# Writing a 19-step loop of a graph-convolution, scan and LSTM kernel out in full, and loading C rows for GpSimd by broadcast from a scratch tensor

**Profile.** The page is one execution under the profiler, slowest core; times in us unless marked ns, Lnnn a source line. Parts: engine busy times, 40 slices in busy tenths (PEclk is TensorE's granted clock), DMA queues, the critical chain, the costliest instruction groups (busy, mean ns, idle before and its releaser), DMA issues.

```text
span 1686.2 us, 21143 instructions
## 1 busy us (share of the span) xinstructions
PE 1551.6 (92%) x5282; PEld 797.4 (47%) x5282; DVE 1463.6 (87%) x1668; ACT 1002.9 (59%) x2093; POOL 1051.1 (62%) x490
## 2 busy tenths in 40 slices
PE   6999999999899989999999999999987678999994
PEld 2444434444344434343444444344432226999993
DVE  8406999999899999999999999899998995557998
ACT  2254666667575747575766666575757554555552
POOL 4024978787777869787878787878776851001221
PEclk9999999999999999999999999999998899999997
DMA  8977756666567666666667666666620202000002
GB/s 310 345 251 244 251 204 237 219 222 226 199 226 234 210 223 218 223 232 207 218 224 237 202 234 216 208 230 213 229 75 0 94 6 106 0 0 0 0 0 100
DMA packets 52073, 298.31 MB, mean 177 GB/s; under 512 B 5522, under 2 KB 5522, under 8 KB 19092
## 3 DMA queue, kind: packets, MB, share of 16 engines
q1 hardware_dynamic: 49680, 293.30, 50.9%
q10 hardware_dynamic: 2308, 4.20, 0.6%
HBM read 285.68 MB, written 11.80 MB: 176 GB/s over the span
## 4 chain that ended last, share of the span: by engine, by line
PE 38%; DVE 29%; issue 14%; ACT 3%; DVEq 2%; POOL 1%; ACTq 0%; POOLq 0%
PE bank L514 20%; DVE work L1118 15%; PE bank L441 7%; DVE work L1068 5%; PE bank L446 3%; PE bank L543 3%; PE bank L559 3%; DVE work L1141 2%; DVE work L1076 2%; PE bank L550 1%; PE bank L552 1%; DVE work L1172 1%; POOL work L918 1%; DVE work L1177 1%; PE bank L485 1%
## 5 line engine op out<-in xcount | busy, mean ns | idle before, releaser
L514 PE MATMUL bank<-ring,xh 128*128 128x512 f32 x2048 | 960.5, 595 | 14.9 <-DVE xh L1006 14.9
L1118 DVE TENSOR_TENSOR_SCAN work<-bank,hstate,work 128x512 f32<-128x512 f32 x512 | 627.5, 1266 | 16.4 <-ACT bank L768 11.1
L903 POOL TENSOR_TENSOR work<-work 128x1024 f32<-128x1024 f32 x210 | 501.8, 2390 | 212.0 <-DVE work L1076 204.0
L514 PEld LDWEIGHTS bank<-ring,xh 128*128 128x128 f32 x2048 | 390.6, 191 | 462.8 <-issue 436.4
L768 ACT ACTIVATE bank<-work,a_neg 128x512 f32<-128x512 f32 x512 | 344.9, 686 | 305.9 <-DVE work L1118 304.3
L1068 DVE TENSOR_TENSOR work<-work,bank 128x1024 f32<-128x1024 f32 x256 | 309.7, 1215 | 39.7 <-issue 16.2
L1076 DVE TENSOR_TENSOR work<-work,bank 128x1024 f32<-128x1024 f32 x182 | 216.2, 1194 | 0.0
L446 PE MATMUL bank<-bc_parts,sel 96*128 96x512 bf16 x512 | 193.9, 388 | 23.4 <-DVE work L1068 17.8
L441 PE MATMUL bank<-work,w_sb 128*128 128x512 f32 (+2 forms) x352 | 181.2, 611 | 36.5 <-ACT work L758 19.1
L968 POOL TENSOR_TENSOR work<-work 128x256 f32 x32 | 28.5, 892 | 237.5 <-ACT work L807 237.5
L863 POOL TENSOR_TENSOR work<-work 128x1024 f32<-128x1024 f32 x48 | 113.6, 2367 | 80.5 <-ACT work L665 80.3
(11 more groups left out here) (144 smaller groups left out, 1582.1 us busy)
## 6 DMA issues: line engine op xcount, KB each, us to landing
ring<-adj_t SPq DMA_DIRECT2D x256, 1024.0 KB, 4.8
xh<-x_rows SPq DMA_DIRECT2D x16, 256.0 KB, 6.4
work<-x_t SPq DMA_DIRECT2D x16, 256.0 KB, 4.7
x_scratch<-work ACTq DMA_DIRECT2D x16, 256.0 KB, 5.2
work<-x_scratch SPq DMA_DIRECT2D x1, 4096.0 KB, 14.0
out_t<-work SPq DMA_DIRECT2D x16, 256.0 KB, 2.8
xl_scratch<-work SPq DMA_DIRECT2D x13, 256.0 KB, 5.3
ring<-xl_scratch SPq DMA_DIRECT2D x1, 3328.0 KB, 12.9
```

Source lines behind the costliest of these rows:

```text
L514: last = nc.tensor.matmul(mixed[:, :], xn[:, j, :], a, start=(j == 0), stop=(j == BLK - 1))
L903: nc.gpsimd.tensor_tensor(out=acc, in0=hc[0] if n == 1 else acc, in1=hc[n % 2], op=ALU.add).then_inc(y_added, 1)
L1118: nc.vector.tensor_tensor_scan(hb[s % 2][:, h, :], da[h], dbu[s % 2][:, h, :], hstate[:, HV * s + h:HV * s + h + 1], ALU.mult, ALU.add).th ...
```

**Starting point.**

- time, median of 3 runs (lowest to highest): 1691.53 us (1689.65 to 1695.6)
- the profiled execution: time / span: 1688.01 us / 1686.2 us
- TensorE matmul busy: 1551.6 us (92%)
- VectorE (DVE) busy: 1463.6 us (87%)
- ScalarE (ACT) busy: 1002.9 us (59%)
- GpSimd (POOL) busy: 1051.1 us (62%)
- queue of hardware DMAs q1: 293.30 MB, 50.9% of 16 engines' span

**Computes.**

```python
x = x + gnn(layernorm(x), adj)
x = x + ffn(layernorm(x))

def gnn(x, adj):                       # D = 128, D_INNER = 256, D_STATE = 16
    h = relu(adj @ x @ gcn_w + gcn_b)
    h = layernorm(h) * ln_g + ln_b
    xc, z = split(h @ w_in)            # 256 + 256
    u = silu(causal_conv4(xc) + conv_b)
    dbc = u @ w_xp                     # 8 + 16 + 16
    dt = softplus(dbc[:, :8] @ w_dt + b_dt)
    B, C = dbc[:, 8:24], dbc[:, 24:]
    def step(hst, inp):                # a scan over the 8192 tokens
        dAt, dBut, Ct = inp            # exp(dt * A), dt * B * u, C
        hst = dAt * hst + dBut         # 256 x 16
        return hst, hst @ Ct
    y = scan(step) + u * D_skip
    return (y * silu(z)) @ w_out

def ffn(x):
    h = lstm(x)                        # one layer, 8192 steps, hidden size 128
    g = argmax(h @ W_lin.T + b_lin); w = g * h; inc = cumsum(w)
    return 2 * h + (inc - w) * fw_att + (inc[-1] - inc) * bw_att
```

**Modification.** All 19 steps are written out, and every semaphore is compared with a constant. In steps 2 to 15 the products with C of states 1, 3, 8, 10 and 14 are made by GpSimd, where before 3, 8 and 10 were. Their C rows come neither from a spreading matmul nor from a copy of ScalarE: ScalarE's queue stores the 16 rows of C of a chunk to a scratch tensor (32 KB), and later loads each of the five rows from there, broadcast to 128 partitions (256 KB in SBUF), into one of two buffers, some slots ahead of its use. So 11 C spreads are left in a step, and no copy. The LSTM's bias, whose two rows now lie in one of the row buffers, is loaded at the start of step 16 rather than of the kernel, and the two matmuls that fold it in stand one slot later. The five calls of `iterations` lose their first argument, which is left out below.

```diff
@@ -70,7 +70,8 @@
 SHARED = [("gcn", 0, "pre"), ("cen", 1, "pre"), ("var", 2, "pre"), ("xc0", 4, "pre"), ("xc1", 4.5, "pre"),
           ("z0", 5.5, "pre"), ("z1", 6.5, "pre"), ("dbc", 9, "pre"), ("dt0", 10, "pre"), ("dt1", 10.5, "pre"),
           ("out", 11.5, "post"), ("pcen", 12.5, "post"), ("pvar", 13.5, "post")]
-POOL_HC = (3, 8, 10)
+POOL_HC = (1, 3, 8, 10, 14)
+C_LOAD = {0: 1, 2: 3, 6: 8, 8: 10, 12: 14}
 PRE_STEPS = sum(s[2] == "pre" for s in SHARED)
 POST_STEPS = sum(s[2] == "post" for s in SHARED)
 
@@ -116,11 +117,19 @@
     return per * cs + sum((m in POOL_HC) == on_pool for m in range(n + 1))
 
 
+def c_spreads(cs, n):
+
+    if isinstance(cs, int) and cs >= NC - 2:
+        return (DS - len(POOL_HC)) * (NC - 2) + DS * (cs - (NC - 2)) + n + 1
+    return hc_count(cs, n, False)
+
+
 def build(nc, adj_t, x_rows, x_t, weights, vectors, lstm_bias, out_t):
     F32, BF, I32 = mybir.dt.float32, mybir.dt.bfloat16, mybir.dt.int32
     ALU, ACT, AX = mybir.AluOpType, mybir.ActivationFunctionType, mybir.AxisListType
 
     x1_dram = nc.dram_tensor("x1_scratch", (NC, P, CH), F32, kind="Internal").ap()
+    c_dram = nc.dram_tensor("c_scratch", (NC, DS, CH), F32, kind="Internal").ap()
     xl_dram = nc.dram_tensor("xl_scratch", (NC, P, CH), F32, kind="Internal").ap()
 
     ctx = ExitStack()
@@ -148,7 +157,8 @@
         bc_parts = [sb(f"bc_parts{i}", [PARTS * BC, CH], BF) for i in range(2)]
         bc_mid = sb("bc_mid", [PARTS * BC, CH], BF)
         hstate = sb("hstate", [P, DS * HV])
-        bias_rows = sb("bias_rows", [2, 4 * D])
+        c_two = sb("c_two", [P, CH])
+        bias_rows = c_two[0:2, :]
         first_row = sb("first_row", [2, P])
         less_first = sb("less_first", [P, P])
         flag = sb("flag", [1, 1], I32)
@@ -186,7 +196,7 @@
         psq, prs = sq, rs
         yp = halves(carve(W2))
         xlc = carve(CH)
-        c_one = carve(CH)
+        c_rows = [carve(CH), c_two[:, :]]
 
         def by_token(ap):
             return ap.rearrange("p h (s t) -> p h s t", s=SPC)
@@ -263,6 +273,8 @@
         x_in = [sem(f"x_in{i}") for i in range(XG)]
         adj_in = [sem(f"adj_in{i}") for i in range(RING)]
         xt_in = [sem(f"xt_in{i}") for i in range(2)]
+        c_row_in = [sem(f"c_row_in{i}") for i in range(2)]
+        c_stored = sem("c_stored")
 
         row_sum, row_mean, row_centred, row_sq = sems("row_sum row_mean row_centred row_sq")
         row_var, row_ln, row_rstd, xn_ready = sems("row_var row_ln row_rstd xn_ready")
@@ -297,17 +309,12 @@
 
         block = ctx.enter_context(nc.Block())
 
-        def iterations(eng, step):
+        def iterations(step):
 
 
             def flags(k):
                 return k < NC, 1 <= k <= NC, 2 <= k <= NC + 1, 3 <= k <= NC + 2
-            for k in range(4):
-                step(k, k % 2, *flags(k))
-            with eng.Fori(4, NC - 1, 2) as k:
-                step(k, 0, True, True, True, True)
-                step(k + 1, 1, True, True, True, True)
-            for k in range(NC, NC + 3):
+            for k in range(NC + 3):
                 step(k, k % 2, *flags(k))
 
         def wait_hc(eng, cs, n):
@@ -392,11 +399,9 @@
                 pe.wait_ge(fold_ready, 6)
                 pe.wait_ge(bias_loaded, 16)
                 nc.tensor.matmul(mixed[:, :], less_first[:, :], W("w_ih"), start=True, stop=False)
-                nc.tensor.matmul(mixed[:, :], first_row[:, :], bias_rows[:, :], start=False, stop=True).then_inc(folded, 1)
+                nc.tensor.matmul(mixed[:, :], first_row[:, :], bias_rows, start=False, stop=True).then_inc(folded, 1)
 
             def step(k, par, adj, pre, scan, post):
-                if isinstance(k, int) and k == NC:
-                    fold_bias()
                 if isinstance(k, int) and k == 1:
 
                     pe.wait_ge(consts_in, 32)
@@ -447,12 +452,17 @@
                                      rows[:, :], start=True, stop=True).then_inc(ready, 1)
 
                 def spread_c(n):
-                    if drains(k) and (cs > NC - 2 or n >= 1):
-                        pe.wait_ge(c_copied, hc_count(cs, n - 1, True))
-                    elif n >= 2 and n - 2 in POOL_HC:
-                        pe.wait_ge(c_copied, hc_count(cs, n - 2, True))
-                    else:
-                        wait_hc(pe, cs, n - 2)
+                    if drains(k):
+                        if cs == NC - 2 and n == 0:
+                            pe.wait_ge(hc_done, hc_count(cs - 1, DS - 1, False))
+                        else:
+                            pe.wait_ge(c_copied, DS * (cs - (NC - 2)) + n)
+                    elif n in POOL_HC:
+                        return
+                    elif n >= 2:
+                        wait(pe, hc_done, hc_count(cs, n - 2, False))
+                    elif not (isinstance(cs, int) and cs == 0):
+                        pe.wait_ge(hc_done, hc_count(cs - 1, DS + n - 2, False))
                     spread(c_bank, c_ready, DS + n, 0 if drains(k) else n)
 
                 def spread_b(s):
@@ -493,6 +503,8 @@
                             shared_step(name)
 
                 for s in range(16):
+                    if isinstance(k, int) and k == NC and s == 1:
+                        fold_bias()
                     if scan and not drains(k) and s >= 1:
                         spread_c(s - 1)
                     if drains(k) and scan and s == 0:
@@ -612,7 +624,6 @@
 
         @block.scalar
         def _(act):
-            act.dma_start(bias_rows[:, :], lstm_bias).then_inc(bias_loaded, 16)
             act.preload_act_table_set(LN_EXP)
             act.wait_ge(consts_ready, 1)
 
@@ -634,6 +645,9 @@
 
             def step(k, par, adj, pre, scan, post):
                 cs, q = k - 2, 1 - par
+                if isinstance(k, int) and k == NC:
+                    act.wait_ge(pool_hc_done, len(POOL_HC) * (NC - 2))
+                    act.dma_start(bias_rows, lstm_bias).then_inc(bias_loaded, 16)
 
                 def written(name):
                     act.wait_ge(shared_written, shared_index(name, k, pre, post) + 1)
@@ -693,8 +707,10 @@
                         act.preload_act_table_set(LN_EXP)
                     if s == 9:
                         written("dbc")
+                        wait(act, c_stored, 16 * (k - 1))
                         nc.scalar.activation(dbc[0:XPW, :], shared[0:XPW, :], ACT.Copy).then_inc(shared_read, 1)
                         act.wait_ge(shared_read, shared_index("dbc", k, pre, post) + 1)
+                        act.dma_start(c_dram[k - 1], dbc[DS:2 * DS, :]).then_inc(c_stored, 16)
                         nc.scalar.activation(bc_parts[q][:, :], dbc[0:PARTS * BC, :], ACT.Copy).then_inc(high_ready, 1)
                     if s == 10:
                         for h in range(HV):
@@ -734,15 +750,18 @@
 
                 def copy_c(n):
 
-                    act.wait_ge(c_ready, DS * cs + n + 1)
-                    if drains(k):
-                        act.wait_ge(adj_used, PIECES * NC)
-                        wait_hc(act, cs, n - 2)
-                        dest = c_sb[n % 2]
-                    else:
-                        wait(act, pool_hc_done, hc_count(cs, n, True) - 1)
-                        dest = c_one
-                    nc.scalar.activation(dest, c_bank[0 if drains(k) else n % 2][:, :], ACT.Copy).then_inc(c_copied, 1)
+                    act.wait_ge(c_ready, c_spreads(cs, n))
+                    act.wait_ge(adj_used, PIECES * NC)
+                    wait_hc(act, cs, n - 2)
+                    nc.scalar.activation(c_sb[n % 2], c_bank[0][:, :], ACT.Copy).then_inc(c_copied, 1)
+
+                def load_c(n):
+
+                    i = POOL_HC.index(n)
+                    b = (par + i) % 2
+                    act.wait_ge(c_stored, 16 * (cs + 1))
+                    wait(act, pool_hc_done, hc_count(cs, n, True) - 2)
+                    act.dma_start(c_rows[b], c_dram[cs, n:n + 1, :].broadcast_to([P, CH])).then_inc(c_row_in[b], 16)
 
                 def save_state(c, n):
 
@@ -771,8 +790,8 @@
                             save_state(cs, s - 1)
                         elif not (isinstance(k, int) and k == 2):
                             save_state(cs - 1, DS - 1)
-                    if scan and not drains(k) and s - 1 in POOL_HC:
-                        copy_c(s - 1)
+                    if scan and not drains(k) and s in C_LOAD:
+                        load_c(C_LOAD[s])
                     if pre:
                         pre_part(planned(k, s, "pre"))
                     if post:
@@ -904,7 +923,14 @@
                                             op=ALU.add).then_inc(y_added, 1)
 
                 def make_hc(n):
-                    pool.wait_ge(c_copied, hc_count(cs, n, True))
+                    if drains(k):
+                        pool.wait_ge(c_copied, DS * (cs - (NC - 2)) + n + 1)
+                        c = c_sb[n % 2]
+                    else:
+                        i = POOL_HC.index(n)
```

(16 more changed lines are left out.)

**After the run.** The edit saved 2.7% of the run time.

The changed kernel takes 1647.83 us (median of 4 runs, 1644.2 to 1649.25), beside 1692.11 us for the kernel before (median of 4): a ratio of 0.9734, with a 95% interval of 0.9709 to 0.9758.

What follows compares the result with a forecast made beforehand. It took TensorE (77.58 us) and VectorE (77.68 us busy of 80) to bind a step together, TensorE the tighter after the change. 1691.5 - 41 (loop 16, C rows 25) + 2 = 1652 us, 1638 to 1668 us for 8 in 10.

Steps and rivals of the forecast that it cites:

- 16 us for the loop: Ten looped steps, 79.9 us each, should each take the 78.3 us of written-out step 3: 10 x 1.6 = 16 us.
- 25 us for the C rows: Products with C: VectorE loses 2.4 us a step, TensorE 1 to 1.9; 1.8 us off each of 14 steps.
- 2 us given back at step 16: At step 16 the bias arrives late and ScalarE waits for the fold ahead of the first exp: some 2 us lost.
- TensorE is then the tighter one: In the pipeline's steps, after VectorE loses 2.4 us and TensorE 1 to 1.9, TensorE binds more than VectorE.
- The rival: GpSimd behind at turns or late C row holds VectorE's scans over 3 us a step: about 1702 us; slower given 0.04.

**Why the prediction was right, and where its terms were off.**

The forecast was 1652 us, out of 16 us for the loop, 25 us for the C rows and 2 us given back at step 16. The kernel took 1647.8 us. The direction and the size were right; two terms were too small in the gain, one too small in the loss, and one reason was wrong. That the sum came within 4 us is in part luck.

**Main cause.** Two gains of about equal size: the branches back of the loop are gone, and VectorE makes two products fewer in each step. With nothing but the loop written out the kernel took 1671.6 us against 1692.4 us; with the C rows as well it took 1647.8 us. The C rows were not tried with the loop kept, so that the two gains don't depend on each other is not shown. In the pipeline of 16 chunks a step went from 79.9 us on average to 78.1 and then to 75.7 us. Over the profiled spans the account closes: 18.1 us from the loop, 32.4 us from the C rows (the start of step 16, less the delay below: 1228.2 us with only the loop written out, 1199.7 - 3.9 = 1195.8 us in the changed kernel), 3.9 us given back in step 15 and 7.8 us behind it (447.7 against 439.9 us). 18.1 + 32.4 - 3.9 - 7.8 = 38.8 us, as 1686.2 - 1647.4.

**The loop: right in size, read from a step with the wrong name.** The prediction took the 4.07 us that ScalarE is idle at the end of a pair, ended by nothing in the trace, for the branch back, and for every step the 78.3 us of one that it called written out: 16 us. Written out alone, every step took 78.12 us, and the span fell by 18.1 us. The 78.3 us were those of step 4, the first step in the loop (ScalarE's copy at 290.72 us, where it begins, is the fourth of the 16 of steps 1 to 16, and steps 0 to 3 are written out). It served as well only because it has no branch back at either end: the steps beside a branch took 79.4 to 80.4 us, steps 4 and 15 took 78.3 and 78.2 us. So the cost is that of the five branches back, some 3.6 us each, and the semaphore numbers worked out from the loop variable cost 0.2 us a step at most. The Trainium skill says in "Runtime: NRT & Kernel Launch", section "Instruction fetch mechanics", that a taken branch out of the prefetched window waits for a fetch and that prefetch is purely sequential. The traces agree: VectorE is idle for 3.3 us at a pair's end and not in the written-out kernel, and in the 16 us around such a branch the instruction queue loads five blocks of 8 KB (five engines take the branch), in the written-out kernel two in the 16 us around the same turn. No run separates the fetch from the other work of an engine at a loop's end.

**The C rows: right in sum, 1.8 us a step forecast and 2.40 us measured** (78.12 - 75.72). The step of the prediction that failed is "TensorE is then the tighter one". Moving two products from VectorE to GpSimd, with all spreads and copies kept, took 1.79 us off a step by itself; the route of the rows (five spreads and the copies fewer) gave the other 0.61 us. So VectorE was the engine to relieve first, and there was still something to gain from it in the changed kernel: when VectorE was spared a further 1.9 us by one wait on GpSimd, the changed kernel fell from 1647.8 to 1633.9 us. There, at 74.56 us a step with 99% of the stretch matmul, TensorE is the limit by its busy time; no run took work from it alone at that point. The prediction saw the two engines equally busy, which was right, but equal shares don't tell which one holds the other at the turn of a step.

**What it missed: one VectorE instruction of 1.2 us that takes 3.** VectorE's `scalar_tensor_tensor` with both inputs in SBUF took 1.22 us when no GpSimd instruction was under way as it began, and 2.83 to 3.13 us when an add was. The kernel before had it at 2.83 to 2.90 us in its steady steps, as here (its timeline, with the add that was under way), so this was to be seen ahead of the change, and the prediction's sum took its busy time for work.

```profile
669.42 2.85 DVE L1040 SCALAR_TENSOR_TENSOR work<-work 128x1024 f32<-128x1024 f32 x1
...
668.83 2.36 POOL L903 TENSOR_TENSOR work<-work 128x1024 f32<-128x1024 f32 x1 [0.16 <-POOL work L918]
```

The test was direct: in the written-out kernel with three products, holding that one add back until VectorE was done cut the instruction to 1.22 us, the step from 78.12 to 76.50 us, and the time from 1671.6 to 1649.4 us, nearly as much as the whole change of the C rows brought. The Trainium skill, "SBUF — State Buffer", section "Who interferes with whom", states that a VectorE instruction with two SBUF inputs contends with a GpSimd instruction that reads SBUF, that the port pair which the two share is an exclusive lock, and that the order of issue decides who is blocked. The traces agree both ways round: the VectorE instruction ends 1.1 us behind the add that it found running, so that nearly all of its 1.22 us come after the add, and an add that began 0.02 us behind it took 3.41 instead of 2.36 us.

This meeting also explains a puzzle. With only three products on GpSimd, and their rows by broadcast, a step took 75.57 us, no more than with five (75.72 us), because the order of the two instructions had turned round. With the meeting away in both, five were faster by 1.01 us a step (74.56 against 75.57 us).

**The given-back part: 2 us forecast, 11.7 us in the traces.** The prediction saw the bias load waited for, and not that ScalarE waits for GpSimd's last product ahead of it, and so ahead of the copy that begins step 16. Step 15 took 79.66 instead of 75.7 us for that. With the bias loaded at the start of the kernel the step was 75.74 us and the time 1640.2 us, 7.7 us below the changed kernel. The error in this term (some 10 us) and those in the two gains (2 and 7 us) nearly cancel; the forecast is closer than its parts. Some 5 us behind the start of step 16 are not explained by the bias: the part took 445.3 us with the early bias, and 440.0 us in the kernel before. In the windows there (1235 to 1275 us of the one, 1286 to 1326 us of the other) TensorE's granted clock averaged 0.81 and 0.91. The two traces show what that costs: about 60 us behind the start of step 16 the same four matmuls took 3.78 us at a granted clock of 0.50 (1.2 GHz), and 1.98 us at 1.00 (2.4 GHz) in the kernel before, and VectorE waited 6.85 instead of 3.94 us for the spread behind them. Shortly before, TensorE had been idle for 1.65 us in the one and for 1.36 us in the other. From 55 us behind that start on, VectorE took 37.1 us for the scans for which it took 32.2 us in the kernel before; that 4.9 us is the size of what is left. What brings the lower clock about was not tried, and stays open.

**The rival did not occur.** It had GpSimd falling behind, or a row landing late, for over 3 us a step. GpSimd went from 80% to 90% busy, the loads landed in 4.3 to 4.4 us (medians), and no VectorE scan waited for either in steps 5 to 13.

**What to carry to other kernels.**

Where two engines are equally busy, find which one is idle because of the other before naming the tighter one, and look in the rows for an instruction whose mean is far above what its size costs elsewhere in the kernel: here 2.8 us for 128x1024 elements, beside 1.2 us for others of that size, was worth 22 us of 1672, by one wait on the engine that had slack. A pair loop run by five engines cost 18 us over its five branches back; price it against a step of the same trace that has no branch at either end. A buffer lent to a late load puts the wait for its last user on the path of whatever engine issues that load.

**What the runs showed of the hardware that was not expected.**

- Holding GpSimd back by 2 us a step made the kernel faster with GpSimd at 91% busy (1647.8 to 1633.9 us): the add was merely moved to behind VectorE's instruction.
- 0.02 us ahead were enough to turn round who is held: with three products by broadcast, at 648.45 us the VectorE instruction began first and took 1.22 us, and the add that began at 648.47 us took 3.41 us.
- The same four matmuls took 3.78 us at a granted clock of 0.50 and 1.98 us at 1.00, in a stretch of the drain where two kernels do the same work.
- 70 loads of one 2 KB row to 128 partitions (256 KB each) went beside 1 MB adjacency loads at 250 GB/s and left these at 4.9 us to landing, from 4.8 us.
